# Edge messages: one gather in 64 moved from GpSimd to single-row transfers by SyncE

## The chip, the cores and the metric

The kernel runs on one core of a Trainium2 chip. The core has five engines with instruction queues of their own: TensorE (PE), VectorE (DVE), ScalarE (ACT), GpSimd (POOL) and SyncE (SP), and 16 DMA engines that carry what the queues issue. They meet only at semaphores. The metric is the device time of the whole kernel in microseconds (us); lower is better.

## The reference, cut to what matters

The kernel is a graph network of two layers with mixtures of experts between them, on 6250 nodes of 256 features and 100000 edges sorted by destination. The change touches the second graph layer alone, and there the messages along the edges:

```python
def _L1_gnn_ref(x, edge_index, edge_attr, W_edge, b_edge, ...):
    src, dst = (edge_index[0], edge_index[1])
    e = edge_attr @ W_edge + b_edge
    msg = jax.nn.relu(x[src] + e)
    agg = jax.ops.segment_sum(msg, dst, num_segments=x.shape[0])
    h = (1.0 + eps) * x + agg
    ...
```

`x` is the normalized table of nodes, `x[src]` a row of 256 fp32 numbers (1 KB) per edge, `edge_attr` 128 numbers per edge.

## The kernel before, in words

The phases run one after the other: front and node scores, attention over the edges, the first mixture of experts, the edge messages (`phase_edge_messages`), the node layers, the second mixture. Between phases the engines meet.

In the edge messages the edges come in 98 batches (`NB`) of 1024 (`EB`), each of 8 chunks (`CB`) of 128 edges (`P`). Messages live in a ring of 4 slots in on-chip memory (`msg`, `RING`). All engines run the same order of batches and are held together by semaphores:

- **POOL** gathers, for each chunk, 128 rows of the table `mem.xn_table` by the edges' source numbers `mem.src_idx` into `msg[:, s, j, :]` (line 2202), one indirect transfer per chunk; the numbers lie in on-chip memory. From the fifth batch on it first waits on `slot_read` that the slot's former messages have been summed. The semaphore `landed[s]` counts what has arrived in slot s.
- **SP** loads the 512 KB of `edge_attr` of a batch into one of two buffers `attr` (line 2191). The load of batch b waits on `tr_done` until PE has transposed batch b - 2.
- **PE**, for batch b, transposes `attr` of batch b + 2 (line 2267), multiplies the transposed edges of batch b + 1 by `We` (line 2278), and sums the messages of batch b by destination with a 0/1 matrix `member` (line 2285; as a rule two such sums of 8 products). The first transpose adds one to `slot_read`.
- **DVE** waits for the gathered rows of batch b + 1 and for PE, and adds the two (line 2226), makes the next `member` (line 2213) and adds the sums of batch b to the accumulator (lines 2234, 2236).
- **ACT** takes the transposed edges out of PSUM (line 2321) and applies the relu (line 2331).

Reading a word of memory into an engine's register is an instruction, TENSOR_LOAD: lines 97, 1365 and 1785 read one word, line 108 reads two with one instruction. A transfer whose address is in a register has a register operation (FUSED_REGOPS) and a MOVE ahead of it.

Of the kernel before, what the change touches and what calls it, by code (L numbers as in the profile page):

```python
# [13 lines left out]
P = 128  # L14
N = 6250
D = 256
# [13 lines left out]
CB = 8  # L30
EB = CB * P
NB = -(-E // EB)
# [41 lines left out]
def new_semaphore(nc, mem, ctx, name):  # L74
    s = ctx.enter_context(nc.semaphore(name))
    mem.used.setdefault(mem.stage, []).append(s)
    return s


def gather_semaphore(nc, mem, name):  # L80

    return mem.top.enter_context(nc.semaphore(name))
# [9 lines left out]
def body_pairs(eng, mem, body):  # L92

    at = slice(body, body + 1) if isinstance(body, int) else bass.ds(body, 1)
    word = eng.value_load(mem.ranges[0:1, at])
    first = eng.snap((word & FIELD).with_bounds(min_val=0, max_val=NT - 1))
    count = eng.snap(((word >> COUNT_AT) & FIELD).with_bounds(min_val=1, max_val=NT))
    further = eng.snap(((word >> FURTHER_AT) & FURTHER_FIELD).with_bounds(min_val=0, max_val=NB * (NT - 1)))  # L100
    before = eng.snap(further + body)
    return first, count, before, further
# [459 lines left out]
def tile_at(tensor, t, w=None):  # L562

    if isinstance(t, int):
        return tensor[:, t, :] if w is None else tensor[:, t, 0:w]
    ap = tensor[:, bass.ds(t, 1), :] if w is None else tensor[:, bass.ds(t, 1), 0:w]
    return ap.rearrange("p a f -> p (a f)")


def col(tensor, t):  # L570
    return tensor[:, t:t + 1] if isinstance(t, int) else tensor[:, bass.ds(t, 1)]


def tile_of(first, r):

    return (first + r).with_bounds(min_val=0, max_val=NA - 1)


def bodies(eng, do):

    with eng.Fori(0, NB // 2 - 1) as i:
        do(2 * i, 0, i)
        do(2 * i + 1, 1, i)
    do(NB - 2, 0, NB // 2 - 1)
    do(NB - 1, 1, NB // 2 - 1)


def cols(tensor, at, n):
    return tensor[:, at:at + n] if isinstance(at, int) else tensor[:, bass.ds(at, n)]
# [6 lines left out]
def last_plus(n, b):  # L596
    return not isinstance(b, int) or b + n < NB
# [1533 lines left out]
            phase_combine(nc, mem, m, out)  # L2131


def phase_edge_messages(nc, mem, a, acc):

    mem.stage += 1

    RING = 4
    with ExitStack() as ctx:
        sb = lambda n, s, d=fp32: ctx.enter_context(nc.sbuf_tensor(f"em_{n}", s, d))  # L2140
        pb = lambda n, s: ctx.enter_context(nc.psum_tensor(f"em_{n}", s, fp32))
        sem = lambda n: new_semaphore(nc, mem, ctx, f"em_{n}")
        We = sb("We", [P, D])
        msg = sb("msg", [P, RING, CB, D])
        attr = sb("attr", [P, 2, CB, ED])
# [7 lines left out]
        add_done, relu_done = sem("add_done"), sem("relu_done")  # L2153
        first_ready, more_ready = sem("first_ready"), sem("more_ready")
        summed, acc_done, slot_read = sem("summed"), sem("acc_done"), sem("slot_read")
        landed = [gather_semaphore(nc, mem, "em_landed" + str(s)) for s in range(RING)]
        attr_in = [sem(f"attr_in{s}") for s in range(2)]
        block = ctx.enter_context(nc.Block(no_gpsimd_drain=True))

        def batches(eng, do):  # L2160

            rounds = (NB - 3) // RING
            with eng.Fori(0, rounds) as i:
                for s in range(RING):
                    do(RING * i + s, s, i)
            for b in range(rounds * RING, NB):
                do(b, b % RING, b // RING)

        def is_further(r):

            return (r + (P // 2 - 2)) >> 6

        @block.sync
        def _(sp):
            sp.dma_start(We[:, :], a["L1_gnn_W_edge"]).then_inc(w_in, 16)

            def load(b, s, i):
                sp.wait_ge(tr_done, 2 * b + 2)
                if isinstance(b, int) and b == NB - 1:

                    full = LAST_E // P
                    at = b * EB

                    sp.dma_start(attr[0:LAST_E % P, s, full, :], a["edge_attr_128"][at + full * P:E, :]).then_inc(part_in, 16)
                    sp.wait_ge(part_in, 16)
                    sp.dma_start(attr[:, s, 0:full, :], a["edge_attr_128"][at:at + full * P, :]
                                 .rearrange("(c p) f -> p c f", p=P)).then_inc(attr_in[s], 16)
                else:
                    rows = a["edge_attr_128"][b * EB:(b + 1) * EB, :] if isinstance(b, int) else \
                        a["edge_attr_128"][bass.ds(b * EB, EB), :]  # L2190
                    sp.dma_start(attr[:, s, :, :], rows.rearrange("(c p) f -> p c f", p=P)).then_inc(attr_in[s], 16)
            bodies(sp, load)

        @block.gpsimd
        def _(pool):
            for b in range(NB):
                s = b % RING
                if b >= RING:
                    pool.wait_ge(slot_read, b - RING + 2)
                for j in range(CB):  # L2200
                    c = b * CB + j
                    pool.indirect_dma_start(msg[:, s, j, :], None, mem.xn_table[:, :],  # L2202
                                            bass.IndirectOffsetOnAxis(ap=mem.src_idx[:, c:c + 1].bitcast(u32), axis=0))\
                        .then_inc(landed[s], 16)

        @block.vector
        def _(dve):
            dve.sem_inc(acc_done, 1)
            nc.vector.memset(acc[:, :, 0:D], 0.0).then_inc(cleared, 1)
            dve.wait_ge(cleared, 1)  # L2210

            def mark(dst, b, r):
                return nc.vector.scalar_tensor_tensor(dst[:, :, :], mem.iota_row[:, :].unsqueeze(1).to_broadcast([P, CB, P]),
                                                      col(mem.neg_base, r),
                                                      cols(mem.key_e, b * CB, CB).unsqueeze(2).to_broadcast([P, CB, P]),
                                                      op0=ALU.subtract, op1=ALU.is_equal)

            def mark_first(b, s):
                mark(member[s % 2], b, 0).then_inc(first_ready, 1)

            def add(b, s, i):
                dve.wait_ge(landed[s], 16 * CB * (i + 1))
                for h in range(2):
                    half = slice(h * HC, (h + 1) * HC)
                    dve.wait_ge(e_done, 2 * b + (h + 5))
                    nc.vector.tensor_tensor(msg[:, s, half, :], ps_e[h][:, :, :], msg[:, s, half, :], ALU.add)\  # L2226
                        .then_inc(add_done, 1)

            def accumulate(q, b, t, bank):
                dve.wait_ge(acc_done, q + 1)  # L2230
                dve.wait_ge(summed, q + 2)
                sums = ps_a[:, bass.ds(bank, 1), 0:D].rearrange("p a f -> p (a f)")
                after = (t + 1).with_bounds(min_val=0, max_val=NA - 1)
                nc.vector.scalar_tensor_tensor(tile_at(acc, t, D), sums, col(mem.in_first, b), tile_at(acc, t, D),
                                               op0=ALU.mult, op1=ALU.add)
                nc.vector.scalar_tensor_tensor(tile_at(acc, after, D), sums, col(mem.in_next, b), tile_at(acc, after, D),  # L2236
                                               op0=ALU.mult, op1=ALU.add).then_inc(acc_done, 1)

            mark_first(0, 0)
            add(0, 0, 0)  # L2240

            def body(b, s, i):
                first, count, before, further = body_pairs(dve, mem, b)
                with dve.If(count > 1):
                    with dve.Fori(1, count) as r:
                        dve.wait_ge(summed, before + r + is_further(r))
                        mark(member[2], b, r).then_inc(more_ready, 1)
                        accumulate(before + (r - 1), b, tile_of(first, r - 1), is_further(r).with_bounds(min_val=0, max_val=1))
                if last_plus(1, b):
                    add(b + 1, (s + 1) % RING, i + (s + 1) // RING)  # L2250
                    mark_first(b + 1, s + 1)
                accumulate(before + (count - 1), b, tile_of(first, count - 1), is_further(count).with_bounds(min_val=0, max_val=1))
            batches(dve, body)
# [349 lines left out]
```

## Time and profile before

| | us |
|---|---|
| median of 3 runs | 3462.2 |
| lowest and highest run | 3461.42, 3469.5 |
| span of the profiled execution | 3462.2 |
| edge messages, from POOL's first gather to the engines' meeting after them | 1801 to 2805 |

A profile is one execution. A group of instructions is told with its count, busy time and mean; "idle before" is the time in which its engine stood still ahead of it, with what ended the wait. SP's instructions stand under "SPq" with the least, median and greatest duration in ns. PEclk is the granted clock of PE as a share of full speed.

### The profile page before, as it was taken

To read this page: it belongs to the slowest core of one execution; us is meant where nothing else is said; L and a number is where in the kernel's file an instruction comes from. 1 tells how busy PE (TensorE), PEld (TensorE's weight loads), DVE (VectorE), ACT (ScalarE), POOL (GpSimd) and SP (SyncE) were. 2 spreads that over 40 slices of the span, in tenths; PEclk is the share of its full clock that TensorE was granted. 3 is DMA by queue.
4 is the path that set the end of the run, shared out by engine and by line. 5 is a ranking of instruction groups with operands and counts; after the bars stand their busy time and mean duration, and the time that the engine had idled before them with its cause. 6 is when DMAs were issued, how large, how long until landed. Compare 5 with 4: busy or idle time off the path is not lost. (4 is left out here: it accounts for less than half of the span.)

```text
span 3462.2 us, 51174 instructions
## 1 busy us (share of the span) xinstructions
PE 2496.0 (72%) x12468; PEld 1997.4 (58%) x12469; DVE 1593.5 (46%) x3496; ACT 1320.4 (38%) x2875; POOL 1896.4 (55%) x2005
## 2 busy tenths in 40 slices
PE   5366666766666537999618888888887878649993
PEld 4244444544444436888507777777676744437772
DVE  5366666666666850111284444444444454621115
ACT  5444444444444324344343323323333224624441
POOL 0577777777775372222117777777777710653331
PEclk9688787787888658999859999999999989769996
DMA  5455555555553352222365555555555410432236
GB/s 155 131 141 145 139 140 140 145 139 140 145 139 101 110 211 87 85 78 82 120 204 155 159 156 155 159 153 159 153 158 159 144 30 2 147 128 87 86 86 253
DMA packets 319925, 459.47 MB, mean 133 GB/s; under 512 B 56729, under 2 KB 213962, under 8 KB 319498
## 3 DMA queue, kind: packets, MB, share of 16 engines
q0 software_dynamic: 94560, 261.75, 25.3%
q1 hardware_dynamic: 212888, 180.18, 17.6%
q10 hardware_dynamic: 12276, 15.62, 1.3%
q14 instruction: 167, 1.37, 0.1%
q8 instruction: 34, 0.56, 0.1%
HBM read 376.96 MB, written 80.39 MB: 132 GB/s over the span
## 5 line engine op out<-in xcount | busy, mean ns | idle before, releaser
L603 POOL DMA_INDIRECT room<-h_table,src_idx x784 | 749.5, 956 | 351.4 <-issue 238.6
L2202 POOL DMA_INDIRECT em_msg<-xn_table,src_idx x784 | 749.0, 955 | 332.8 <-issue 238.5
L1113 PE MATMUL at_ps<-room,at_member 128*128 128x264 f32 x1568 | 491.6, 468 | 65.2 <-DVE room L969 59.7
L2278 PE MATMUL em_pse<-em_We,em_attr_t 128*128 128x256 f32 x1552 | 399.1, 416 | 157.6 <-DVE em_msg L2226 157.6
L2226 DVE TENSOR_TENSOR em_msg<-em_pse,em_msg 128x1024 f32<-128x1024 f32 x196 | 230.9, 1219 | 552.7 <-DMA em_msg<-xn_table,src_idx 552.7
L2331 ACT ACTIVATE em_msg<-em_msg 128x1024 f32<-128x1024 f32 x196 | 207.2, 1057 | 684.6 <-DVE em_msg L2226 677.4
L2278 PEld LDWEIGHTS em_pse<-em_We,em_attr_t 128*128 128x128 f32 x1552 | 314.3, 207 | 226.5 <-DVE em_msg L2226 172.5
L1113 PEld LDWEIGHTS at_ps<-room,at_member 128*128 128x128 f32 x1568 | 339.7, 228 | 145.7 <-DVE room L969 78.5
L2285 PE MATMUL em_psa<-em_msg,em_member 128*128 128x256 f32 x1584 | 361.0, 382 | 4.5 <-DVE acc L2236 4.5
L2285 PEld LDWEIGHTS em_psa<-em_msg,em_member 128*128 128x128 f32 x1584 | 303.8, 192 | 45.8 <-DVE acc L2236 4.9
L1823 POOL DMA_INDIRECT y_table<-room,m0e_dest x104 | 99.3, 955 | 298.2 <-DVE room L1844 282.7
L969 DVE TENSOR_TENSOR room<-room,at_psw 128x1024 f32<-128x1024 f32 x196 | 236.6, 1208 | 0.5 <-issue 0.5
L1185 ACT ACTIVATE at_apart<-iota_row,key_e 128x128 bf16<-128x128 f32 x784 | 233.6, 386 | 0.2 <-issue 0.2
L1823 POOL DMA_INDIRECT y_table<-room,m1e_dest x102 | 97.8, 959 | 224.4 <-DVE room L1844 207.6
L1081 PE MATMUL at_pst<-ident,at_score 128*128 128x128 f32 x49 | 22.9, 468 | 261.1 <-DVE at_score L896 261.1
L1867 PE MATMUL m0e_psh<-room,acc 128*128 128x256 f32 x832 | 190.1, 382 | 4.1 <-issue 4.1
L1877 PE MATMUL m0e_psy<-m0e_w,acc 128*128 128x256 f32 x832 | 188.2, 380 | 0.0
L1903 ACT ACTIVATE acc<-m0e_psh,m_b 128x256 f32<-128x256 f32 x208 | 98.5, 473 | 219.3 <-PE m0e_psh L1867 219.3
L2267 PE MATMUL em_pst<-ident,em_attr 128*128 128x128 f32 x784 | 103.2, 275 | 101.2 <-DMA em_attr<-in_edge_attr_dram 101.2
L1867 PEld LDWEIGHTS m0e_psh<-room,acc 128*128 128x128 f32 x832 | 154.5, 192 | 31.4 <-issue 4.5
L1903 ACT ACTIVATE acc<-m1e_psh,m_b 128x256 f32<-128x256 f32 x204 | 96.6, 473 | 180.1 <-PE m1e_psh L1867 180.1
L1877 PEld LDWEIGHTS m0e_psy<-m0e_w,acc 128*128 128x128 f32 x832 | 154.4, 191 | 18.5
(403 smaller groups left out, 3833.4 us busy)
## 6 DMA issues: line engine op xcount, KB each, us to landing
em_attr<-in_edge_attr_dram SPq DMA_DIRECT2D x97, 512.0 KB, 4.1
room<-x_sorted SPq DMA_DIRECT2D x105, 258.0 KB, 2.7
at_dst_row<-dst_flat SPq DMA_DIRECT2D x98, 256.0 KB, 4.0
room<-h_table,src_idx POOLq DMA_INDIRECT x784
at_resets<-reset_flat SPq DMA_DIRECT2D x784, 8.0 KB
em_msg<-xn_table,src_idx POOLq DMA_INDIRECT x784, 2.8
room<-in_x_dram SPq DMA_DIRECT2D x12, 896.0 KB, 10.5
cn_rows<-y_table SPq DMA_DIRECT2D x5, 1792.0 KB, 10.2
```

The costliest lines, as they stand in the source:

```text
L603: pool.indirect_dma_start(msg[:, s, j, :], None, mem.h_table[:, :], bass.IndirectOffsetOnAxis(ap=mem.src_idx[:, c:c + 1].bitcast(u32), axi ...
L969: nc.vector.tensor_tensor(part[:, :, 0:HD], part[:, :, 0:HD], of_part.unsqueeze(2).to_broadcast([P, HC * HEADS, HD]), ALU.mult).then_inc(m ...
L1113: ins = nc.tensor.matmul(sums[which], member[which][:, j, :], msg[:, s, c, :], start=(j == 0), stop=(j == CB - 1))
L1185: ins = nc.scalar.activation(apart[p][:, j, :], mem.iota_row[:, :], ACT.Abs, bias=col(mem.key_e, b * CB + j), scale=-1.0)
L1823: pool.indirect_dma_start(mem.y_table[:, :], bass.IndirectOffsetOnAxis(ap=dest[:, j:j + 1].bitcast(u32), axis=0), y[:, j, :], None).then_i ...
L1867: ins = nc.tensor.matmul(ps_h[:, (l * HB + b) % 2, 0:EN], W[l][:, e, k, b * P:(b + 1) * P], src_t[:, k, :], start=(k == 0), stop=(k == kb ...
L1877: ins = nc.tensor.matmul(ps_y[:, j % 2, 0:D], hT[hiddens - 1][:, k, j * P:(j + 1) * P], W[hiddens][:, e, k, :], start=(k == 0), stop=(k == ...
L2202: pool.indirect_dma_start(msg[:, s, j, :], None, mem.xn_table[:, :], bass.IndirectOffsetOnAxis(ap=mem.src_idx[:, c:c + 1].bitcast(u32), ax ...
L2226: nc.vector.tensor_tensor(msg[:, s, half, :], ps_e[h][:, :, :], msg[:, s, half, :], ALU.add)\
L2278: ins = nc.tensor.matmul(ps_e[h][:, j, :], attr_t[:, s % 2, c * P:(c + 1) * P], We[:, :], start=True, stop=True)
L2285: ins = nc.tensor.matmul(ps_a[:, bank, 0:D], marks[:, j, :], msg[:, s, j, :], start=(j == 0), stop=(j == CB - 1))
L2331: nc.scalar.activation(msg[:, s, half, :], msg[:, s, half, :], ACT.Relu).then_inc(relu_done, 1)
```

## The change

The batches of the edge messages are seen in 12 turns (`TURNS`) of 8 (`TURN`). In the last batch of each turn POOL gathers 7 chunks in place of 8. The 128 rows of the missing chunk come from SP instead: behind the `edge_attr` load of each of the turn's 8 batches it reads 16 source numbers (`SIDE`) from `a["src"]` in HBM into registers and issues 16 transfers of one row each into a staging buffer `side`. After the eighth batch it waits for all 128 rows and for the slot to be free, moves the buffer into the slot with one transfer, waits for that, and adds one to `side_ready`, on which DVE waits ahead of its addition. SP's loop runs over turns instead of pairs of batches.

```diff
+def fetch_rows(nc, eng, table, numbers, to, at, fetched):
+    _, nodes = nc.values_load_multi_w_load_instructions(numbers, engines=[eng.engine], min_val=0, max_val=N - 1)
+    for p, node in enumerate(nodes):
+        eng.dma_start(to[at + p:at + p + 1, :], table[bass.ds(node, 1), :]).then_inc(fetched, 16)
...
     RING = 4
+    TURN = 2 * RING
+    TURNS = (NB - 1) // TURN
+    SIDE = P // TURN
...
+        side = sb("side", [P, D])
+        side_in, side_moved, side_ready = sem("side_in"), sem("side_moved"), sem("side_ready")
...
-            bodies(sp, load)
+
+            sp.sem_inc(side_ready, 1)
+            with sp.Fori(0, TURNS) as i:
+                for u in range(TURN):
+                    b = TURN * i + u
+                    load(b, u % 2, (TURN // 2) * i + u // 2)
+                    at = (b + (TURN - 1 - u)) * EB + (CB - 1) * P + u * SIDE
+                    fetch_rows(nc, sp, mem.xn_table, a["src"][bass.ds(at, SIDE)].unsqueeze(0), side, u * SIDE, side_in)
+                sp.wait_ge(side_in, 16 * P * i + 16 * P)
+                sp.wait_ge(slot_read, TURN * i + (TURN - 1 - RING + 2))
+                sp.dma_start(msg[:, RING - 1, CB - 1, :], side[:, :]).then_inc(side_moved, 16)
+                sp.wait_ge(side_moved, 16 * i + 16)
+                sp.sem_inc(side_ready, 1)
+            for b in range(TURNS * TURN, NB):
+                load(b, b % 2, b // 2)
...
-                for j in range(CB):
+                for j in range(CB - 1 if b % TURN == TURN - 1 and b < TURNS * TURN else CB):
...
             def add(b, s, i):
-                dve.wait_ge(landed[s], 16 * CB * (i + 1))
+                if s < RING - 1:
+                    dve.wait_ge(landed[s], 16 * CB * (i + 1))
+                else:
+                    turns = (i + 1) >> 1
+                    dve.wait_ge(landed[s], 16 * (CB - 1) * (i + 1) + 16 * ((i + 2) >> 1))
+                    dve.wait_ge(side_ready, turns + 1)
```

## Rows read from the trace of the kernel before

**Rows 1.** The page's 40 slices of the span: POOL's busy tenths, PE's granted clock

```profile
POOL 0577777777775372222117777777777710653331
PEclk9688787787888658999859999999999989769996
```

**Rows 2.** Stretches: attention, middle of the edge messages; length, busy time by engine, clock

```profile
116.10:1104.30 988.20, 633.24 (x3804) 458.70 (x3804) 613.25 (x1350) 439.51 (x1272) 749.50 (x784) 0.80 0.51 141
1900.00:2303.00 403.00, 337.55 (x1604) 288.88 (x1603) 173.38 (x200) 123.43 (x160) 305.51 (x321) 0.96 0.53 156
```

**Rows 3.** Waits, edge messages: who for whom, us, times, longest

```profile
DVE em_msg L2226 <- DMA em_msg<-xn_table,src_idx: 552.7, 97, 6.2
POOL em_msg L2202 <- issue: 238.5, 783, 0.3
...
PE em_pse L2278 <- DVE em_msg L2226: 157.6, 96, 2.7
...
PE em_pst L2267 <- DMA em_attr<-in_edge_attr_dram: 101.2, 2, 101.0
```

**Rows 4.** The gathers of the attention and of the edge messages

```profile
L2202 POOL DMA_INDIRECT em_msg<-xn_table,src_idx x784 | 749.0, 955 | 332.8 <-issue 238.5
...
L2202 POOL DMA_INDIRECT em_msg<-xn_table,src_idx x784: 942/946/1672, 1801.2 to 2787.7; - x196
...
L603 POOL DMA_INDIRECT room<-h_table,src_idx x784: 942/946/1707, 116.1 to 1103.3; - x196
```

**Rows 5.** In order of time: one batch, then the stage's last sum; start, length

```profile
2105.07 2.36 DVE L2226 TENSOR_TENSOR em_msg<-em_pse,em_msg 128x1024 f32<-128x1024 f32 x2 [5.73 <-DMA em_msg<-xn_table,src_idx]
...
2109.91 3.62 PE L2285 MATMUL em_psa<-em_msg,em_member 128*128 128x256 f32 x16
...
2115.14 2.35 DVE L2226 TENSOR_TENSOR em_msg<-em_pse,em_msg 128x1024 f32<-128x1024 f32 x2 [5.73 <-DMA em_msg<-xn_table,src_idx]
...
2796.25 6.76 PE L2285 MATMUL em_psa<-em_msg,em_member 128*128 128x256 f32 x16 [4.45 <-DVE acc L2236]
```

**Rows 6.** SP's edge_attr line, and issues with KB and us to landing

```profile
L2191 SPq DMA_DIRECT2D em_attr<-in_edge_attr_dram x97: 372/378/388, 1801.2 to 2740.1; - x97
L2191 SPq FUSED_REGOPS  x96: 46/46/58, 1801.1 to 2728.3; - x96
L2191 SPq MOVE em_attr<-in_edge_attr_dram x96: 29/29/38, 1801.2 to 2728.4; - x96
...
em_attr<-in_edge_attr_dram SPq DMA_DIRECT2D x97, 512.0 KB, 4.1
...
em_We<-in_L_gnn_W_edge_dram SPq DMA_DIRECT2D x1, 128.0 KB, 2.1
...
em_attr<-in_edge_attr_dram SPq DMA_DIRECT2D x1, 16.0 KB, 1.9
```

**Rows 7.** SP's small transfers of the attention: all, nine of them, 16 in time

```profile
L837 SPq DMA_DIRECT2D at_resets<-reset_flat x784: 311/421/1603, 128.6 to 1083.8; - x196
...
L837 SPq DMA_DIRECT2D at_resets<-reset_flat x9: 419/420/485, 213.0 to 216.8; - x9
...
212.19 8.50 SPq L837 DMA_DIRECT2D at_resets<-reset_flat  x16
```

**Rows 8.** SP's transfers of one row of 1 KB; SP's loop operations

```profile
L839 SPq DMA_DIRECT2D at_chain_reset<-chain_flat x49: 273/279/297, 137.2 to 1084.3; - x49
...
L581 SPq FUSED_REGOPS  x48: 59/65/71, 1801.0 to 2709.0; - x48
L581 SPq ALU_OP  x48: 32/33/37, 1802.4 to 2728.9; - x48
L581 SPq COMPARE_BRANCH  x48: 40/45/53, 1802.5 to 2729.0; - x48
```

**Rows 9.** Loads of registers: one word (1365, 1785), two words (108); DVE's register operations

```profile
L1365 SPq TENSOR_LOAD <-m_plan x14: 275/860/1162, 1278.7 to 3059.9; - x14
L1365 SPq TENSOR_LOAD <-m_plan x1: 462/462/462, 1278.7 to 1278.7; - x1
L1785 SPq TENSOR_LOAD <-m_plan x32: 262/268/366, 1311.4 to 3389.0; - x32
...
L1785 ACTq TENSOR_LOAD <-m_plan x28: 274/280/734, 1316.4 to 3371.4; - x28
...
L108 DVEq FUSED_REGOPS  x66: 53/64/71, 161.6 to 1027.3; - x66
L108 ACTq TENSOR_LOAD <-ranges x49: 480/497/707, 127.7 to 1060.3; - x49
```

## The prediction

> **What bounds the kernel now.** I read the page first for where the time lies, then the stage that the diff touches: its stretches, its waits, the rows of its gathers, one batch in order of time, and last what SyncE (SP) can issue in a batch, because that is where the work goes. The page shows the edge-message stage as the stretch in which GpSimd (POOL) stands at 7 tenths in slice after slice [rows 1]. In its middle the five engines are each short of full: PE is busy 337.55 of 403 us, POOL 305.51 [rows 2]. The waits say who is late: VectorE waits 552.7 us for gathered rows, 97 times, and PE waits for VectorE; POOL itself waits for nothing but its own issue [rows 3]. So the gathers go back to back: busy 749.0 us and 238.5 us between them over 784, 1.26 us each, 8 to a batch, 10.08 us a batch [rows 4]. One batch in order of time agrees: VectorE's additions start at 2105.07 and again at 2115.14, each after 5.73 us of waiting for rows [rows 5]. PE needs 337.55 / 403 x 10.07 = 8.43 us of a batch. The batch ends when its gathers do; 12 gathers fewer would be worth up to 12 x 1.26 = 15.1 us.
>
> The profiled execution has a span of 3462.2 us, which is also the median of the runs, so sums are made against it with nothing around it. About 0.3% (10 us) is what a measurement of this kernel can tell from no change.
>
> **What is removed.** One gather in 64: 12 x 1.26 = 15.1 us of POOL. The batch that has 7 gathers lasts 8.8 us on POOL, and PE's 8.43 us still fits, so all 15.1 us would come through if nothing else becomes late.
>
> **What is added to SP.** Today SP issues one edge_attr transfer a batch: a register operation of 46 ns, a move of 29, the transfer 378 [rows 6]. Between instructions of SP lie some 40 ns: nine transfers of 420 ns start from 213.0 to 216.8, 3.8 / 8 = 0.47 us apart [rows 7]. So that is 453 + 3 x 40 ns = 0.57 us, and for the rest of the batch SP waits. The change gives it, in every batch of the 12 turns:
>
> - *16 row transfers from an address in a register.* The nearest transfer is a row of 1 KB into one partition, 279 ns in 49 cases; a register address costs an operation of 46 and a move of 29 ahead of each transfer [rows 6, 8]. With three gaps: 46 + 29 + 279 + 120 = 474 ns, times 16 = 7.58 us. Below: without gaps 354 ns, 5.7 us. Above: small transfers in a row took 8.50 us for 16, 0.53 us each, with operation, move and two gaps 0.69 us, 11.0 us [rows 7].
> - *16 node numbers into registers, ahead of the transfers that need them.* No row shows a load of a register from HBM, nor one of 16 words; all loads here read on-chip memory. One word takes SP 268 ns; ScalarE takes 280 for one word and 497 for two, so a further word costs 217 [rows 9]. Below: 268 + 15 x 217 = 3.5 us. Above: SP's loads between its own transfers took 860 ns in the median; 16 of these are 13.8 us. I take one dear first word and cheap ones behind it, since rows show that several words go in one instruction: 860 + 15 x 217 ns = 4.12 us.
> - *The bounds on each node number* (0 to N - 1): no row shows a check. Below nothing; above two register operations per number at 46 + 40 ns, 2.8 us; I take one, 1.38 us. The address of the 16 numbers: two such operations, 0.17 us.
>
> A batch costs SP 0.57 + 7.58 + 4.12 + 1.38 + 0.17 = 13.82 us, against 10.08 us that POOL needs.
>
> After each eighth batch SP stands still: for the last rows to land (a small transfer here took 1.9 us), for the move of the staging buffer (as large as the load of We, 128 x 256, 2.1 us from issue to landing), and the loop's operations, 0.3 us [rows 6, 8]: 4.3 us. Its wait on slot_read costs nothing: that count comes two batches of SP earlier. Queued behind these waits on SP is the edge_attr load of the next batch, and PE's transposes wait for that.
>
> A turn of 8 batches: 8 x 13.82 + 4.3 = 114.9 us on SP, against 64 x 1.26 = 80.6 us on POOL. **So SP becomes the bound.** It runs ahead by two batches (a load waits only for the transposes of two batches before, and lands in 4.1 us [rows 6]); that hides one late load, not a rate. What is late next is edge_attr: PE's transposes wait for it, then VectorE for PE, then POOL for a free slot.
>
> *Sum:* 12 x (114.9 - 80.6) = +412 us; the start and the two last batches stay as they are. 3462 + 412 = **3874 us**.
>
> What I cost at nothing: VectorE's extra wait and register operations (five operations by its row of 64 ns [rows 9], 0.3 us, inside its 5.73 us of idle time [rows 5]; uncovered, once in four batches, 7 us in all). The row transfers' load on the DMA engines: gathers took 946 ns in the median in the attention stage too, where SP issued its 784 small transfers beside them [rows 4, 7], so gathers do not slow. PE's clock: in the attention stage, with PE busy 633 of 988 us, the granted clock was 0.80, against 0.96 here [rows 2]; PE would be busy 8.43 / 13.8, much the same share, so 8.43 x 0.96 / 0.80 = 10.1 us at most, still under 13.8. If it fell to the lower level for good (16 products then took 6.76 us instead of 3.62 [rows 5]), PE's 8.43 would be 15.7 us, and the turn 126 us: 4007 us.
>
> The rows of loads say 217 ns for each further word of on-chip memory [rows 9]. The Trainium skill, Runtime: NRT & Kernel Launch, section Instruction fetch mechanics, gives about 200 ns a register for loads from HBM, in bulk too. By that figure the 16 words would be an estimated 3.2 us, the turn 107.5 us, the time 3785 us.
>
> **Rivals.**
> *A. SP fits, and the gain comes through.* Then POOL stays the bound and the time is 3462 - 15 = 3447 us. For it: SP waits through most of a batch today. Against: SP's turn must stay under 80.6 - 1.3 = 79.3 us, that is 9.4 us a batch; with the edge_attr load, address and rows at 0.57 + 0.17 + 7.58 that leaves 1.05 us for 16 words, 0.07 us each, and even with rows at their lower bound, 3.0 us, 0.19 each. The cheapest word in any row costs 0.217. The gain begins only where both are cheaper than every row. If SP lands between (a turn of 80 to 81.5 us) its lateness takes back what the gathers give and nothing is measured. The Trainium skill, DMA: Bandwidth & Descriptors, section Issuing engines are not separate DMA queues, speaks for this rival: the time to start a transfer on a sequencer is usually small beside the transfer. Here the row is 0.28 us of issue [rows 8], small beside a landing of 1.9, but 16 stand in one queue, which the landing does not.
> *B. Each number is a trip of its own to HBM.* Then 16 loads at 0.46 us (SP's first load of the run [rows 9] took 462 ns) plus a gap are 8.0 us, the turn 146 us, the time 4248; at 0.86 us, 14.4 us, 197 us, 4860. For it: HBM is farther than the memory that the rows read. Against: one instruction takes several words, and the second costs less than the first.
> *C. The chunk arrives late though SP keeps up.* The move is issued after the eighth load of a turn, two batches (20 us) ahead of the addition that needs it, and takes 4.3 us: hidden. Only a late SP makes it late, and that is the forecast.
>
> **How the numbers follow.** Forecast 0.73, B 0.15, A 0.08 for the gain and 0.04 for no change. The bounds all taken together give turns of 84 to 231 us (3500 to 5270), too wide. Low end: loads 3.5, no checks, rows halfway to their lower bound, 6.6: 8 x 10.9 + 4.3 = 91 us, 3590; I put it at 3560, where A is left out. High end: rows halfway up, 9.3, and words at 0.56 us, between 0.46 and 0.87: 8 x 20.4 + 4.3 = 167 us, 4500; the dearer half of B is left out. Faster 0.08, same 0.04, slower 0.88.
>
> **What the changed profile would show.** SP without pause through the stage, with 1536 transfers of 1 KB and the loads between them; one batch then shows the true price of 16 words. PE's transposes wait for edge_attr in hundreds of microseconds, where the waits now show one at the start [rows 3]. VectorE no longer waits for gathered rows; POOL waits for slot_read. The stage lasts some 1416 us instead of 1004. It would be wrong if words came for a tenth of a microsecond, or if row transfers cost far less than 0.35 us: then POOL still goes back to back and the stage is 15 us shorter.

## The result and the profile after

The changed kernel takes 4063.3 us (median of 4 runs, 4059.3 to 4066.4) against 3462.2 us: ratio 1.173 (after over before), 95% interval 1.1715 to 1.1744, 601 us slower. The forecast was 3874 us, inside a range of 3560 to 4500.

The edge messages take the loss. Their first transfer stands at 1811.3 us and that of the next phase at 3403.9, 1592.6 us, against 1800.5 to 2804.9, 1004.4 us, before: +588.2 us. The phases ahead of them were 10.8 us longer in this execution, those behind them 1.4. They are the same code; over the other kernels' profiles below, the start of the stage lies anywhere from 1801.6 to 1809.1 us, so I put no part of that on the change.

The page's slices of the changed kernel, POOL and the granted clock, answering [rows 1]:

```profile
POOL 0677777777627222215444454445444441073331
PEclk9688888887865999957888888888888888878997
```

POOL's 7 tenths of the edge messages are now 4 and 5. The stage as one stretch (length, busy time of PE, PEld, DVE, ACT, POOL, then clock, DMA share and GB/s), answering [rows 2]:

```profile
1811.00:3404.00 1593.00, 994.09 (x3936) 838.22 (x3936) 455.57 (x494) 323.43 (x392) 760.67 (x772) 0.81 0.34 98
```

No engine with arithmetic is near full, and the DMA engines do less than before, 0.34 of their time against 0.53. PE is busy 62% of the stage at a mean clock of 0.81, in between the two levels of 1.2 and 2.4 GHz (0.5 and 1 of full speed); in the attention a share of 64% went with 0.80 [rows 2]. Its 994 us over 98 batches are 10.1 us a batch, longer than before and still far under what a batch now takes. The waits of the stage, answering [rows 3]:

```profile
DVE em_msg L2257 <- PE em_pse L2309: 976.6, 192, 16.4
...
PE em_pst L2298 <- DMA em_attr<-in_edge_attr_dram: 690.2, 97, 100.3
POOL em_msg L2228 <- PE em_pst L2298: 598.7, 94, 12.0
```

VectorE no longer waits for gathered rows but for PE; PE's transposes wait for edge_attr before nearly every batch, 690 us in all (100 of them before the stage); POOL waits for the transposes, which is slot_read. The chain has turned round: edge_attr is last, and what delivers edge_attr is SP's queue. Its instructions, by line: edge_attr (2203), the numbers and their checks (2136), the rows (2138), the staging move (2214), the loop (2206), answering [rows 6 to 9]; after the line of the edge_attr transfers stands their time to landing:

```profile
L2203 SPq DMA_DIRECT2D em_attr<-in_edge_attr_dram x97: 394/404/431, 1812.1 to 3362.7; - x97
L2203 SPq FUSED_REGOPS  x96: 37/51/58, 1811.9 to 3343.9; - x96
L2203 SPq MOVE em_attr<-in_edge_attr_dram x96: 29/29/39, 1812.0 to 3344.0; - x96
...
DMA to landing us min/median/max: 3.9/4.1/4.7
...
L2136 SPq FUSED_REGOPS  x1632: 37/147/176, 1814.3 to 3352.1; - x182
L2136 SPq SEQ_ASSERT  x1536: 18/18/37, 1816.5 to 3352.3; - x192
L2136 SPq TENSOR_LOAD <-in_src_dram_ptr x96: 1202/1848/2154, 1812.5 to 3344.5; - x96
L2136 SPq ALU_OP  x96: 38/42/66, 1814.4 to 3346.5; - x96
L2136 SPq TENSOR_LOAD <-in_src_dram x96: 1688/1710/1972, 1814.5 to 3346.6; - x96
...
L2136 SPq SEQ_ASSERT  x16: 18/18/24, 2204.8 to 2208.6; - x16
...
L2138 SPq FUSED_REGOPS  x1536: 37/37/48, 1820.4 to 3358.9; - x192
L2138 SPq MOVE em_side<-xn_table x1536: 29/29/38, 1820.5 to 3359.0; - x192
L2138 SPq DMA_DIRECT2D em_side<-xn_table x1536: 217/227/308, 1820.5 to 3359.1; - x192
...
L2206 SPq COMPARE_BRANCH  x1: 53/53/53, 2326.5 to 2326.5; - x1
L2206 SPq FUSED_REGOPS  x1: 65/65/65, 2329.0 to 2329.0; - x1
```

Two things here had no row before. Ahead of the 16 numbers stands a second load, of the pointer to `src` (in_src_dram_ptr), as dear as the numbers themselves. And a check is a register operation of 147 ns and an assertion: 16 assertions start from 2204.8 to 2208.6, 3.8 / 15 = 0.253 us apart. The edge_attr transfers still land 4.1 us after their issue, as before [rows 6]: they are issued late, not carried slowly.

From the first edge_attr transfer to the one behind the twelfth turn lie 3362.7 - 1812.1 us, 129.2 us a turn. SP's transfers in order of time show one batch, and then the end of a turn:

```profile
2200.29 0.42 SPq L2203 DMA_DIRECT2D em_attr<-in_edge_attr_dram  x1
2208.82 6.82 SPq L2138 DMA_DIRECT2D em_side<-xn_table  x16
2215.93 0.41 SPq L2203 DMA_DIRECT2D em_attr<-in_edge_attr_dram  x1
...
2316.02 6.79 SPq L2138 DMA_DIRECT2D em_side<-xn_table  x16
2324.26 0.53 SPq L2214 DMA_DIRECT2D em_msg<-em_side  x1
2329.25 0.43 SPq L2203 DMA_DIRECT2D em_attr<-in_edge_attr_dram  x1
```

A batch of SP is 15.6 us here, 15.4 on the mean. Of the end of a turn, 2322.8 to 2329.0, 6.2 us: 1.4 us pass until the last rows have landed and the move is issued, 2.0 until it has landed (issued at 2324.26, the loop's operations follow at 2326.4), and 2.5 between the loop's branch at 2326.5 and the next instruction at 2329.0.

### The profile page after: what moved, and what is told of

It reads as the page before. It is cut to its first block and busy times, and to the rows that moved or that the text cites. A ratio compares the mean times of both kernels' runs of the same rounds, so it can differ in the third digit from the quotient of the medians.

```text
span 4062.6 us, 59265 instructions
## 1 busy us (share of the span) xinstructions
PE 2662.0 (66%) x12468; PEld 2124.2 (52%) x12469; DVE 1610.2 (40%) x3496; ACT 1341.0 (33%) x2875; POOL 1908.4 (47%) x1993
## 5 line engine op out<-in xcount | busy, mean ns | idle before, releaser
L2228 POOL DMA_INDIRECT em_msg<-xn_table,src_idx x772 | 760.7, 985 | 898.9 <-PE em_pst L2298 598.7
L2257 DVE TENSOR_TENSOR em_msg<-em_pse,em_msg 128x1024 f32<-128x1024 f32 x196 | 239.9, 1224 | 988.8 <-PE em_pse L2309 976.6
L2298 PE MATMUL em_pst<-ident,em_attr 128*128 128x128 f32 x784 | 177.7, 401 | 690.2 <-DMA em_attr<-in_edge_attr_dram 690.2
L2298 PEld LDWEIGHTS em_pst<-ident,em_attr 128*128 128x128 f32 x784 | 140.2, 207 | 728.7 <-issue 694.8
L2309 PE MATMUL em_pse<-em_We,em_attr_t 128*128 128x256 f32 x1552 | 487.1, 483 | 0.0
L2309 PEld LDWEIGHTS em_pse<-em_We,em_attr_t 128*128 128x128 f32 x1552 | 393.2, 261 | 74.6
L2352 ACT ACTIVATE em_attr_t<-em_pst 128x512 f32<-128x512 f32 x196 | 116.3, 597 | 831.3 <-PE em_pst L2298 831.0
```

The source lines that it names most:

```text
L2298: ins = nc.tensor.transpose(ps_t[:, h, j * P:(j + 1) * P], attr[:, s % 2, h * HC + j, :], mem.ident[:, :])
L2309: ins = nc.tensor.matmul(ps_e[h][:, j, :], attr_t[:, s % 2, c * P:(c + 1) * P], We[:, :], start=True, stop=True)
```

## The experiments

Theory 1: SP's instructions, one after another, set the pace; the loss is 12 times what a turn of SP lasts longer than a turn of POOL. Theory 2: the row transfers crowd the DMA engines. Theory 3: the staging at the end of each turn sets the pace. Runs that share a chip share its runs of the kernel before; ratios are to those (3467.7, 3468.0 and 3470.1 us for the three groups).

**The checks taken out.**

```diff
-    _, nodes = nc.values_load_multi_w_load_instructions(numbers, engines=[eng.engine], min_val=0, max_val=N - 1)
+    _, words = nc.values_load_multi_w_load_instructions(numbers, engines=[eng.engine])
+    nodes = [word.with_bounds(min_val=0, max_val=N - 1) for word in words]
```

> The changed kernel with the 16 bounds checks of a batch taken out (the numbers are loaded and used as before). In the profile of the changed kernel a check is a register operation of 147 ns and an assertion of 18 ns, 0.252 us from one to the next, 4.03 us a batch. Theory 1, SP's instructions one after another set the pace: a batch of SP falls from 15.4 to 11.4 us, the turn from 129.6 to 97.4 us, the time by 12 x 32.2 = 387 us to about 3677 us, still slower than before. Theory 2, the row transfers crowd the DMA engines and edge_attr and the gathers come late: no change, 4063 us. Theory 3, the staging at the end of a turn (rows landed, buffer moved, then the addition) sets the pace: little change, above 4000 us.

3698.1 us, ratio 1.0662 (1.0643 to 1.0682): 365 of the 601 us are gone, and not one transfer. SP's edge_attr transfers and loads in this kernel:

```profile
L2204 SPq DMA_DIRECT2D em_attr<-in_edge_attr_dram x97: 394/406/433, 1803.3 to 2996.6; - x97
...
L2136 SPq TENSOR_LOAD <-in_src_dram_ptr x96: 1122/1916/2427, 1803.8 to 2980.7; - x96
...
L2136 SPq TENSOR_LOAD <-in_src_dram x96: 1747/1938/2963, 1805.7 to 2983.0; - x96
```

The turn is (2996.6 - 1803.3) / 12 = 99.4 us, 2 us over the expected 97.4, because the loads became dearer (1938 and 1916 ns for 1710 and 1848). Time and turn agree: 12 x (99.4 - 80.6) = 226 us, measured 230.

**The rows alone.**

```diff
-    _, nodes = nc.values_load_multi_w_load_instructions(numbers, engines=[eng.engine], min_val=0, max_val=N - 1)
-    for p, node in enumerate(nodes):
-        eng.dma_start(to[at + p:at + p + 1, :], table[bass.ds(node, 1), :]).then_inc(fetched, 16)
+    for p in range(SIDE_ROWS):
+        eng.dma_start(to[at + p:at + p + 1, :], table[at + p:at + p + 1, :]).then_inc(fetched, 16)
```

> The changed kernel with its 1536 row transfers, its staging move and all its waits, but the rows are 128 fixed rows of the table, so that no number is loaded, none checked and no address is in a register (the messages of the 12 chunks are those of other source nodes). Theory 1: SP needs 0.63 + 16 x 0.27 + 6.2 / 8 = 5.7 us a batch, POOL is the bound again with 12 gathers fewer, 3462 - 15 = 3447 us, up to 3458 if the 11 us that the phases ahead of the stage took longer in the changed kernel's profile belong to it. Theory 2: all transfers are there, so the time stays near 4063 us, at the least clearly above 3462. Theory 3: the staging is there as well, so above 4000 us.

3458.9 us, ratio 0.9975 (0.9964 to 0.9985): all 1536 transfers and 12 stagings are there, and the kernel is a little faster than before. In its waits VectorE stands for gathered rows again and PE's one long wait for edge_attr is the start's:

```profile
DVE em_msg L2259 <- DMA em_msg<-xn_table,src_idx: 543.4, 97, 7.7
...
PE em_pst L2300 <- DMA em_attr<-in_edge_attr_dram: 104.7, 2, 100.8
```

Theories 2 and 3 fall as causes of the loss. These are 128 fixed rows; the version with its numbers on the chip, below, has the 1536 rows of the change and no loss either.

**The numbers alone.** The loop over `eng.dma_start` in `fetch_rows` is taken out, and of the staging only `sp.sem_inc(side_ready, 1)` stays.

> The changed kernel with the loads and checks of the 16 numbers of each batch, but without the row transfers and without the staging move (the 12 chunks add what the slot last held). Theory 1: SP needs 15.4 - 6.9 = 8.5 us a batch, 68 us a turn, less than POOL's 79.3; the time is 3447 to 3458 us, and only the sum of numbers and rows is too much for one queue. Theory 2: 3447 to 3458 us too. Were the loads from HBM themselves what slows others, it would be above 3462 us.

3462.9 us, ratio 0.9985 (0.9976 to 0.9994). Numbers alone fit and rows alone fit; their sum does not. That is what a queue's rate gives, and neither of the other two theories does.

**The ceiling.** `fetch_rows` and the staging are taken out, the shorter gathers stay.

> The ceiling: POOL gathers twelve chunks fewer and nothing stands in their place (the 12 chunks add what the slot last held); SP loads edge_attr alone. Every theory: 12 x 1.26 = 15 us less, 3447 us, ratio 0.9956. If it is not faster, POOL was not what ended a batch.

3456.5 us, ratio 0.9965 (0.9953 to 0.9977): 12 us gained, with an interval of 8 to 16 us in which the 15 forecast lie too. In this kernel's profile the gathers last longer on the mean:

```profile
L2222 POOL DMA_INDIRECT em_msg<-xn_table,src_idx x772 | 741.5, 961 | 329.3 <-issue 234.8
```

961 ns against 955 [rows 4]; in this profile 772 x 6 ns = 4.6 us are given back.

**Half the rate.**

```diff
-    TURN = 2 * RING
+    TURN = 4 * RING
...
-                    turns = (i + 1) >> 1
-                    dve.wait_ge(landed[s], 16 * (CB - 1) * (i + 1) + 16 * ((i + 2) >> 1))
+                    turns = (i + 1) >> 2
+                    dve.wait_ge(landed[s], 16 * (CB - 1) * (i + 1) + 16 * ((3 * i + 6) >> 2))
```

> The changed kernel with its loads and checks as they are, but one size changed: a turn is 16 batches, so SP fetches 8 rows a batch in place of 16 and POOL gathers 6 chunks fewer instead of 12. Theory 1 (SP's instructions one after another set the pace): a batch of SP is 0.63 + 1.85 + 0.18 + 1.0 + 8 x 0.252 + 8 x 0.42 = 9.0 us, with the staging over 16 batches 9.4 us, under POOL's 10.0; the slowdown is gone as a whole and 6 x 1.26 = 7.6 us are gained, ratio 0.998. Theory 2 (the row transfers crowd the DMA engines): half the transfers, half the loss, above 3700 us. Theory 3 (the staging sets the pace): half the stagings, half the loss, above 3700 us.

3472.6 us, ratio 1.0018 (1.0008 to 1.0029). Half the transfers do not leave half the loss, some 300 us; it is gone but for 6 us, as at a threshold. The small gain expected did not come. The gathers of this kernel, with their mean and then with the least, median and greatest duration, and the waits of POOL and PE:

```profile
L2228 POOL DMA_INDIRECT em_msg<-xn_table,src_idx x778 | 757.9, 974 | 330.7 <-issue 236.8
...
L2228 POOL DMA_INDIRECT em_msg<-xn_table,src_idx x778: 942/947/1817, 1809.8 to 2803.5; - x195
```

```profile
POOL em_msg L2228 <- issue: 236.8, 777, 0.3
...
PE em_pst L2298 <- DMA em_attr<-in_edge_attr_dram: 135.7, 20, 100.4
```

POOL waits for nothing but its own issue, so what its gathers last counts in full. Their mean is 974 ns: 778 x 19 ns = 14.8 us, against 6 x 1.26 = 7.6 us saved, +7.2 us; measured +6.2. The median stays where it was (947 ns, 946 before [rows 4]): most gathers are as quick as ever, and some long ones, up to 1.8 us, make the difference (the next version shows what holds them).

**The numbers on the chip.** Without checks, and:

```diff
+            sp.dma_start(numbers[:, :].rearrange("o (t p) -> o t p", p=P),
+                         a["src"][0:TURNS * TURN * EB].rearrange("(t e) -> t e", t=TURNS)[:, TURN * EB - P:].unsqueeze(0))\
+                .then_inc(numbers_in, 16)
...
-                    fetch_rows(nc, sp, mem.xn_table, a["src"][bass.ds(at, SIDE)].unsqueeze(0), side, u * SIDE, side_in)
+                    fetch_rows(nc, sp, mem.xn_table, numbers[0:1, bass.ds(i * P + first, n)], side, first, side_in)
```

> Turns of 8 and 16 rows a batch as in the change, without the checks, and the 1536 source numbers are brought into on-chip memory by one transfer at the start, so that SP loads its registers from there and has no pointer to load. Theory 1: a batch is 0.63 + 0.1 + the 16 words + 6.7 us. If a further word on the chip costs the 217 ns of the two-word loads, the words are 3.5 us, the turn 8 x 10.9 + 6.2 = 93.6 us, the time 3620 us, still slower than before; if they cost as little as from HBM in the changed kernel, 1.9 us, the turn is 81 us and the time 3465 us, no change. Theories 2 and 3: as the kernel without checks, 3698 us.

3470.4 us, ratio 1.0005 (0.9996 to 1.0014): no change, the second of the two outcomes, with words cheaper than either:

```profile
L2136 SPq TENSOR_LOAD <-em_numbers x96: 1137/1146/1178, 1810.2 to 2739.6; - x96
...
L2235 POOL DMA_INDIRECT em_msg<-xn_table,src_idx x772 | 755.0, 978 | 329.4 <-issue 235.0
```

SP now keeps up with POOL, and the gain of 15.1 us goes into the gathers: 772 x 23 ns = 17.8 us. Here 81 of the 772 gathers last over 1 us, before 56 of 784, and these long ones hold the whole growth. What they have in common is VectorE's instruction for `member` (line 2213 before, 2246 here). A batch of the kernel before, and one of the worst cases here:

```profile
2107.35 1.27 DVE L2213 SCALAR_TENSOR_TENSOR em_member<-iota_row,neg_base,key_e 128x1024 f32<-128x1024 f32 x1
2108.43 1.01 POOL L2202 DMA_INDIRECT em_msg<-xn_table,src_idx  x1 [0.30 <-issue]
```

```profile
2529.93 1.27 DVE L2246 SCALAR_TENSOR_TENSOR em_member<-iota_row,neg_base,key_e 128x1024 f32<-128x1024 f32 x1
2530.27 1.75 POOL L2235 DMA_INDIRECT em_msg<-xn_table,src_idx  x1 [0.30 <-issue]
```

Both gathers start while `member` is at work and end 0.82 us after it. So it is in the twelve traces of this case: of 846 gathers that start with more than 0.18 us of a `member` left, 827 end 0.79 to 0.85 us after it; the other 19 start within the first 0.09 us of it and last 0.95 us as usual. No gather that starts outside a `member` lasts over 1 us. `member` follows VectorE's additions, so the later these start, the more of it lies over a gather: from the end of a batch's last gather to the addition it is 1.99 us on the mean before and 2.70 here, over batches with all 8 gathers.

**Turns of 12 and of 16, numbers on the chip, no checks.** `TURN = 3 * RING` with `SIDE = 11`, and `TURN = 4 * RING` with 8 rows.

> A version meant to beat the kernel before: numbers on the chip, no checks, turns of 12 batches with 11 rows a batch (7 in the last), 8 gathers fewer. Theory 1: a batch of SP is 0.63 + 0.1 + 2.4 + 11 x 0.42 = 7.7 us, with staging 8.2 us, under POOL's 9.97; 8 x 1.26 = 10 us are gained, ratio 0.997. Theory 2 or 3: two thirds of the transfers and of the stagings, still slower than before.

3462.2 us, ratio 0.9989 (0.9980 to 0.9998), a smaller gain than the 0.997 expected.

> The same with turns of 16 batches and 8 rows a batch, 6 gathers fewer. Theory 1: SP needs 0.63 + 0.1 + 1.8 + 3.4 = 5.9 us a batch and waits for the rest; 6 x 1.26 = 7.6 us are gained, ratio 0.998, less than with 12 though SP has more to spare. Theory 2 or 3: half the loss, above 3600 us.

3462.9 us, ratio 0.9987 (0.9978 to 0.9996). Both are a little faster than the kernel before and not to be told apart, so that 12 against 16 was not decided. Their loads of 11 (7 in the last) and of 8 words, one kernel each:

```profile
L2136 SPq TENSOR_LOAD <-em_numbers x96: 1327/2438/2482, 1805.9 to 2729.0; - x96
```

```profile
L2136 SPq TENSOR_LOAD <-em_numbers x96: 690/694/722, 1807.9 to 2731.2; - x96
```

Eleven words cost 2438 ns in the median, what the two-word row of before says (268 + 10 x 217 = 2438), and sixteen cost 1146. The place decides. In the version with 11 rows the load of a turn's fourth batch starts at word 33, that of the fifth at word 44:

```profile
L2136 SPq TENSOR_LOAD <-em_numbers x1: 2456/2456/2456, 1828.9 to 1828.9; - x1
...
L2136 SPq TENSOR_LOAD <-em_numbers x1: 1333/1333/1333, 1836.8 to 1836.8; - x1
```

In all eight turns the 11 words at places 0, 44 and 88, multiples of 4, take 1327 to 1362 ns and those at the other places 2433 to 2482; the 7 words, at place 121, take some 1645.

**Twelve rows in place of eleven.** `SIDE = 12`: ten batches with 12 rows, one with 8, one with none.

> As the version with turns of 12, but SP takes 12 rows in each of ten batches, 8 in the eleventh and none in the twelfth. There a load of 11 words took 2438 ns, 217 for each further word, while loads of 16 and of 8 words took 1146 and 694 ns. If a load is cheap where its count and place are multiples of 4, 12 words cost about 0.9 us; if it is cheap only at 8 and 16, 2.7 us. The time should not tell the two apart, as SP has room in both: the ratio stays near 0.999, and the gain over the kernel before is 10.1 us less whatever the gathers' own instructions lengthen by (in the version before this their mean rose from 955 to 963 ns, 6 us).

3460.9 us, ratio 0.9976 (0.9967 to 0.9985): the lowest ratio of the kernels that compute everything, 8 us under the one before.

```profile
L2136 SPq TENSOR_LOAD <-em_numbers x88: 690/920/952, 1809.0 to 2722.1; - x88
...
L2236 POOL DMA_INDIRECT em_msg<-xn_table,src_idx x776 | 747.5, 963 | 330.5 <-issue 236.1
```

Twelve words at a place that is a multiple of 4 cost 920 ns, less than eleven at any place. From 8 to 12 to 16 words a load grows by 226 ns for four words (694, 920, 1146), about what one further word costs elsewhere (217), and 11 words from such a place cost 8 words and three single ones (694 + 3 x 213 = 1333): four words from a multiple of 4 cost about as much as one. That this version is ahead of the one with 11 rows was not expected and is not shown: the two intervals overlap, and the gathers' mean is the same in both, 963 ns.

**Two turns in a loop's body.**

```diff
-            with sp.Fori(0, TURNS) as i:
+            with sp.Fori(0, TURNS // 2) as pair:
+                for k in range(2):
+                    i = 2 * pair + k
```

> The changed kernel with its loop over single turns written as a loop over pairs of turns, all else the same. In the changed kernel's trace SP stands 2.4 us between the loop's branch and the next instruction, against 0.1 us in the short loop of the kernel before. Theory 1, with the branch as part of SP's serial time: 6 branches fewer, 6 x 2.4 = 14.6 us less, ratio to the changed kernel 0.996, about 4049 us. If the pause belongs to the staging or to waits on other engines, it stays at every turn and the time is 4063 us.

4040.5 us against the changed kernel's 4063.3, ratio 0.9944 from the two medians (no interval, they were not run side by side). Its edge_attr transfers, and the end of one pair of turns:

```profile
L2203 SPq DMA_DIRECT2D em_attr<-in_edge_attr_dram x97: 394/404/427, 1805.0 to 3339.1; - x97
...
L2206 SPq COMPARE_BRANCH  x1: 58/58/58, 2313.8 to 2313.8; - x1
L2206 SPq FUSED_REGOPS  x1: 68/68/68, 2316.3 to 2316.3; - x1
```

A turn is (3339.1 - 1805.0) / 12 = 127.8 us, 1.4 less than 129.2, over 12 turns 17 us; 14.6 were expected. The pause belongs to the branch: it stands where the loop goes back, and only there. In the traces of the other versions it goes with the size of the loop's body: some 0.1 us with 10 or 35 instructions of SP (the kernel before, the ceiling), 0.2 with 167 (the rows alone), 2.4 to 3.3 in the median with 322 (the numbers alone) and more. The rest of the 23 us lies ahead of the stage, which began 7 us earlier than in the changed kernel's profile.

The profiles list a queue of the kind "instruction", first of the kernel before, then of the changed one (packets, MB, share):

```profile
q14 instruction: 167, 1.37, 0.1%
...
q14 instruction: 261, 2.14, 0.2%
```

In the changed kernel's trace a packet of it starts 0.9 us behind each of the eleven branches that go back, and none behind the last, which leaves the loop; behind the branches of the rows alone there is none.

## Why the prediction was right, and where its sum was off

*The bound.* Right: POOL's gathers set the pace, and 12 fewer are worth 12 us (8 to 16) with nothing in their place, 15.1 forecast.

*SP becomes the bound, edge_attr is late next, POOL waits for slot_read.* Right, each wait as named. The cause is shown, not argued: with numbers or rows taken out the loss is gone, with the checks alone taken out 365 us are.

*The size.* 412 us forecast, 601 measured, 588 of them in the stage, which 12 x (129.2 - 80.6) = 583 us of SP's turns account for. The sum's terms, per batch:

| us | forecast | measured |
|---|---|---|
| edge_attr load | 0.57 | 0.63 |
| pointer to `src` | none | 1.9 |
| 16 numbers | 4.12 | 1.75 |
| 16 checks | 1.38 | 16 x 0.253 = 4.05 |
| address | 0.17 | 0.3 |
| 16 rows | 7.58 | 6.6 to 6.9 |
| batch | 13.82 | 15.4 |
| end of a turn | 4.3 | 6.2 |

The term that failed is *the bounds on each node number*: I took one register operation of 46 ns per number, with two as the upper bound (2.8 us), and 4.05 us lies beyond it. The check's operation takes 147 ns, an assertion comes behind it. With 2.7 us too little a batch, 12 x 8 x 2.7 = 256 us, it is the largest error, and against it stand *the numbers*, 2.4 us too dear: the price of a further word from a two-word load (217 ns) does not hold for 16 in one load from a multiple of 4 (1710 ns from HBM, 107 each). The Trainium skill, Runtime: NRT & Kernel Launch, section Instruction fetch mechanics, gives about 200 ns a register. That is above what this trace shows for the 16 numbers, and near it only with the pointer's load counted in (1848 + 1710 ns, 3.6 us in all). That pointer load, 1.9 us a batch, I had not foreseen. Rows were 227 ns in place of 279, gaps as assumed. Checks and pointer were 4.6 us a batch too little, numbers and rows together some 3.2 too much: that these cancel in good part is luck, and without it the forecast would have been 300 us further off.

*The end of a turn.* Landing and move came as priced together (3.4 us for 4.0); the 2.5 us after the branch were not in the sum. In the short loop of before, branch and next operation are 0.1 us apart. The body of a turn is now some 700 instructions. The Trainium skill, Runtime: NRT & Kernel Launch, section Instruction fetch mechanics, says that a taken branch to a target outside the two pages that the sequencer holds has to fetch it first. The trace agrees: the pause of 2.5 us has an instruction packet in it 0.9 us behind each such branch, and the short loops have neither.

*What I cost at nothing.* VectorE's wait: right, no row shows it. PE's clock: right, 0.81 and 10.1 us a batch, as forecast. That gathers do not slow: wrong, though it was hidden here. I judged by a median, and the median is still 946 or 947 ns in every version; where POOL is the bound the mean rises from 955 to between 960 and 978 ns, by 69 to 81 gathers of over 1 us in place of 56, and that decides what is left of the gain. What I left out is the wait of a gather for VectorE's `member`. Gathers saved x 1.26 us, less the gathers' count x what their mean grew, against the measured ratio x 3468 us:

| kernel | saved | mean ns | sum, us | measured, us |
|---|---|---|---|---|
| ceiling | 12 | 961 | -10.5 | -12.1 |
| rows alone | 12 | 965 | -7.4 | -8.7 |
| numbers alone | 12 | 969 | -4.3 | -5.2 |
| half the rate | 6 | 974 | +7.2 | +6.2 |
| numbers on chip | 12 | 978 | +2.7 | +1.7 |
| turns of 12, 11 rows | 8 | 963 | -3.9 | -3.8 |
| turns of 16, 8 rows | 6 | 960 | -3.7 | -4.5 |
| turns of 12, 12 rows | 8 | 963 | -3.9 | -8.3 |

Each measured figure has an interval of 3 to 4 us to either side. The sum lies inside it for all but the last; without the growth, the gathers saved alone would lie outside it in five of the eight. Means that differ by 3 ns tell nothing: the attention's gathers, the same code in all, have means of 953 to 956 ns over these profiles. The longer means go with later additions: from a batch's last gather to its addition pass 1.99 us before, 2.03 in the ceiling, 2.12 with rows alone, 2.25 with numbers alone, 2.45 at half the rate and 2.70 with the numbers on the chip. That `member` holds the gathers is read from the traces; no run moved it. Why the additions start later beside a busier SP (later rows, or later edge_attr) is open.

*Rivals.* A (SP fits) did not hold for the change and holds for half its rate, but the gain that it promised went into the gathers. B (each number a trip to HBM) is wrong: 16 numbers cost 1.7 us together, with one load as dear beside them, for the pointer. C (the chunk late though SP keeps up) is wrong: in the rows alone the staging is there, SP keeps up and nothing is lost.

## What to carry to other kernels

Work moved to an idle queue has to be counted by instructions: 16 row transfers are 16 transfers, 16 moves, 16 register operations, their loads, and a check per number, and a queue that waited through most of its batch was over its limit by more than half (15.4 us a batch and the turn's end, for 10.1). Ask of the receiving queue what else it delivers; here a 512 KB load that PE needs stood behind every sixteenth row. There is a threshold in the rate of such a move: at half the rate all but 6 of the 601 us were gone. A median hides some long instructions; what the bounding engine takes is read from the mean, and the long ones can be laid beside what the other engines do at that time.

## What the runs showed of the hardware

A bounds check of a loaded number costs SP 0.253 us from one to the next, over half of what a 1 KB transfer takes with its register operation and move (16 in 6.4 to 6.8 us). A load of 16 words took 1710 ns from HBM, plus 1848 for the pointer, and 1146 ns from on-chip memory; 8 words 694 and 12 words 920, all at places that are multiples of 4; 11 words took 1.3 us at such a place and 2.4 elsewhere. The branch back of a loop of some 700 instructions cost SP 2.5 us, of a short one 0.1. GpSimd's indirect transfers lasted 0.5 to 2.4% longer on the mean in the versions that POOL bounds: one that starts under VectorE's `member` instruction of 1.27 us ends 0.82 us after it (up to 1.96 us in place of 0.95), while one that starts beside the additions or the accumulation is not held.
